# Wide filler products and mask products placed between the groups of relative products

**Trace summary.** How to read it: one execution, slowest core, us unless ns; L and a number is a source line. 1 busy time by engine, 2 the same in 40 slices (tenths; PEclk the granted TensorE clock), 3 DMA queues, 4 the chain that set the end, 5 groups by cost and what they waited for, 6 DMA issues and landing times. The chain is left out here.

```text
span 319.2 us, 5116 instructions; the slowest of 8 cores (313.7 to 319.4 us)
## 1 busy us (share of the span) xinstructions
PE 235.4 (74%) x1712; PEld 187.2 (59%) x1712; DVE 224.4 (70%) x545; ACT 179.6 (56%) x397; POOL 112.0 (35%) x152
## 2 busy tenths in 40 slices
PE   0498894379999999301576526889998279999996
PEld 0498892268888887201322103548798147888875
DVE  5599877957678678688379996673661353878772
ACT  1228792047777998642499728645362116875750
POOL 9783031400355752741675310076900000011311
PEclk9999999869999999655599955895899575999999
DMA  3989880400000000000489515300001200530001
GB/s 92 289 213 157 117 265 3 97 8 0 0 2 0 3 0 1 2 0 13 71 232 306 35 29 71 46 2 2 0 2 37 35 1 1 164 105 0 0 0 33
DMA packets 40661, 19.44 MB, mean 61 GB/s; under 512 B 28820, under 2 KB 37116, under 8 KB 40332
## 3 DMA queue, kind: packets, MB, share of 16 engines
q1 hardware_dynamic: 40156, 18.99, 27.2%
q10 hardware_dynamic: 480, 0.13, 0.2%
HBM read 17.99 MB, written 1.13 MB: 60 GB/s over the span
## 5 line engine op out<-in xcount | busy, mean ns | idle before, releaser
L613 PEld LDWEIGHTS banks<-values,c_t 128*128 128x128 f32 x256 | 33.8, 193 | 6.3 <-DVE c_t L419 1.9
L597 PE MATMUL banks<-q_masked,k_pad 128*128 128x256 f32 x128 | 36.7, 414 | 0.0
L1577 POOL TENSOR_TENSOR KT<-KT,stage_xt 128x512 f32<-128x512 f32 x6 | 7.8, 1293 | 74.7 <-DVE stage_xt L1606 74.7
L613 PE MATMUL banks<-values,c_t 128*128 128x68 f32 x256 | 32.7, 270 | 1.1 <-DVE c_t L419 1.0
L419 DVE TENSOR_TENSOR c_t<-banks,decay 128x512 f32<-128x512 f32 x32 | 22.1, 691 | 13.7 <-ACT decay L690 6.0
L1655 ACT ACTIVATE W_raw<-banks,b_cols 128x512 f32<-128x512 f32 x32 | 21.1, 684 | 10.5 <-PE banks L1677 9.5
L690 ACT ACTIVATE decay<-banks 128x512 f32<-128x512 f32 x32 | 18.9, 595 | 13.4 <-PE banks L604 13.1
L254 POOL TENSOR_TENSOR values<-C,value_mean 64x1024 f32<-64x1024 f32 x8 | 15.5, 1936 | 28.7 <-DVE value_mean L324 28.0
L597 PEld LDWEIGHTS banks<-q_masked,k_pad 128*128 128x128 f32 x128 | 23.7, 205 | 2.6 <-issue 0.3
L568 PE MATMUL banks<-gate_w,C 128*128 128x16 f32 x64 | 14.3, 372 | 12.0 <-DMA C<-in_ctx_t_dram 12.0
L568 PEld LDWEIGHTS banks<-gate_w,C 128*128 128x128 f32 x64 | 14.2, 332 | 12.0 <-issue 12.0
(11 more groups left out here) (336 smaller groups left out, 647.5 us busy)
## 6 DMA issues: line engine op xcount, KB each, us to landing
X<-in_x_dram SPq DMA_DIRECT2D x4, 512.0 KB, 9.1
C<-in_ctx_t_dram SPq DMA_DIRECT2D x4, 512.0 KB, 9.9
k_pad<-in_ctx_t_dram SPq DMA_DIRECT2D x4, 512.0 KB, 10.3
C<-in_ctx_v_dram SPq DMA_DIRECT2D x4, 512.0 KB, 9.0
W_raw<-in_W_dram SPq DMA_DIRECT2D x1, 2048.0 KB, 10.2
C<-weight_dram SPq DMA_DIRECT2D x2, 1024.0 KB, 7.6
pos_right<-pos_dram SPq DMA_DIRECT2D x12, 64.0 KB
CT<-in_ctx_t_dram SPq DMA_DIRECT2D x1, 256.0 KB, 2.9
```

What stands on the lines that cost most here:

```text
L597: ins = pe.matmul(banks[n % SCORE_BANKS].rearrange("p (k c s) -> p k c s", k=MASKS, c=2)[:, :, c, :], m.k_pad[:, 2 * n + c].rearrange("p r ...
L613: ins = pe.matmul(banks[6 + n % 2][:, 4 * W * k:4 * W * (k + 1)], m.c_t[n % 2][:, P * k:P * (k + 1)], tile[:, k], start=True, stop=True)
```

**Starting point.**

- median of 3 executions: 319.84 us (318.38 to 324.87)
- the profiled execution: 322.15 us
- its span on the slowest core (core 5): 319.4 us
- spans of the 8 cores: 313.7 to 319.4 us
- mean granted TensorE clock of that core: 0.872
- TensorE busy: 235.4 us (74%), 1712 products
- VectorE busy: 224.4 us (70%)
- ScalarE busy: 179.6 us (56%)
- GpSimd busy: 112.0 us (35%)

**Reference program.**

```python
q = proj(query, Wq, bq); k = proj(key, Wk, bk); v = proj(value, Wv, bv)   # 16 heads of 8
A = jnp.einsum('bhtd,bhsd->bhts', q, k)
Brel = jnp.einsum('bhtd,tsd->bhts', q, pos_k)
scores = (A + Brel) / math.sqrt(DK)
m = mask[:, None, :, :] == 0
scores = jnp.where(m, neg, scores)
attn = jax.nn.softmax(scores, axis=-1)
attn = jnp.where(m, 0.0, attn)
x = jnp.einsum('bhts,bhsd->bhtd', attn, v)
x = x + jnp.einsum('bhts,tsd->bhtd', attn, pos_v)
```

**Modification.** Ahead of each of the first four groups of relative products stand two wide products whose result is not read; they write the bank that the group is about to fill. Ahead of each of the last four groups stand one such product and one mask product of tile 0 or 1. The mask products of tiles 0 and 1 so move from behind the relative products to between them; those of tiles 2 and 3 stay where they were.

```diff
             for n in range(8):
                 reach(pe, rl.out[n % 4], n // 4)
+                stay_warm(2 if n < 4 else 1, rel_bank[n % 4])
+                if n == 4:
+                    pe.wait_ge(sm.masked, 1)
+                if n >= 4:
+                    mask_half(n // 2 - 2, n % 2)
                 for k in range(8):
...
-        def mask_keys(u):
-            pe.wait_ge(sm.strips, 16 * (u + 1))
-            for j in (2 * u, 2 * u + 1):
-                mask = m.mask_add[:, j, :].unsqueeze(1).to_broadcast([P, 8, S])
-                for half in range(2):
-                    pe.matmul(scores[j][:, 512 * half:512 * (half + 1)].rearrange("p (h s) -> p h s", s=S), m.ident_bf[:, :], mask, start=False, stop=False)
+        def mask_half(j, half):
+            pe.wait_ge(sm.strips, 16 * (j // 2 + 1))
+            mask = m.mask_add[:, j, :].unsqueeze(1).to_broadcast([P, 8, S])
+            pe.matmul(scores[j][:, 512 * half:512 * (half + 1)].rearrange("p (h s) -> p h s", s=S), m.ident_bf[:, :], mask, start=False, stop=False)
...
         scores_of(0)
         relative()
-        pe.wait_ge(sm.masked, 1)
-        mask_keys(0)
         for r in range(4):
             pe.wait_ge(rl.out[r], 2)
         add(0)
         add(1)
         scores_of(1)
-        mask_keys(1)
+        for j in (2, 3):
+            for half in range(2):
+                mask_half(j, half)
         add(2)
```

**After the run.** The kernel now needs 2.2% more time.

The changed kernel takes 327.25 us (median of 4, 324.19 to 327.97), the kernel before 319.51 us (median of 4): a ratio of 1.0219, interval 1.0175 to 1.0262. The ratio and its interval are worked out from the executions in the chip's faster state alone and stand for 7.0 us, while the medians are 7.7 us apart. The 2% line lies inside the interval, so it is slower for certain and slower by over 2% only probably.

A forecast was written before the change was run, and what follows sets the result against it. The prediction took TensorE as the gapless chain of waits where the change acts; with a held clock, 2.7 - 0.8 - 1.7 + 0.8 = about +1.0 us, about +6 us with it lost; forecast 320.9 us, range 318.0 to 324.8 us.

The forecast's parts named there:

- a held clock: Relative stage through first two adds: granted clock stays at 1.0; sum about +1.0 us, taken as likelier than not.
- its own case of +6 us: Same stage: the clock is lost all the same, the 12 wide products cost 5.3 us; about +6 us in all.
- a third of TensorE's time dense is likelier to hold the clock than not: Relative groups: two wide products a group make a third of TensorE's time dense, likelier than not holding the clock.
- the first two adds: Behind the relative products: with a held clock they take 2 x 1.78 us, not 5.26 us, giving back 1.7 us.
- 12 wide products cost about 0.23 us each at full clock: Ahead of the relative groups: 12 added wide products cost about 2.7 us if the clock holds, 5.3 us if not.
- the relative products don't follow the clock: Relative groups: copies came every 0.88 us ahead of and behind the fall, so a held clock doesn't shorten 7.14 us.
- The lost cover of the last copy: Ahead of the first add: moved masks no longer hide VectorE's last copy, so the add waits about 0.8 us.
- The four moved masks: Mask products of tiles 0 and 1, moved between the relative groups: a held clock gives back 0.8 us on them.

**Why the prediction was wrong.**

The forecast was 320.9 us, range 318.0 to 324.8 us, within 2%; measured were 327.25 us. Its bottleneck was right: TensorE is the chain there, and nearly all of the loss lies in one stage, from the first filler or relative product to the end of the second add: 13.27 us before and 20.18 us now, 6.9 us more, as the mean of 8 cores. The forecast summed +1.0 us with a held clock, named +6 us for a lost one, and took the held one as likelier; its range ended below its own case of +6 us. Two steps failed.

**The step "a third of TensorE's time dense is likelier to hold the clock than not" failed.** On 7 of the 8 cores the granted clock went from 1.0 to 0.5 amid the groups, between 5.7 and 8.4 us behind the stage's start, where it had been 2.1 to 3.4 us before. On the eighth it held through the groups and fell as the adds began. The stretch at 0.5 was moved and grew, from a mean of 7.7 to 11.1 us. The forecast had the first two adds fall to 2 x 1.78 = 3.56 us; they rose from a mean of 4.31 to 5.92 us, 1.6 us lost. It had counted 1.7 us gained, from the 5.26 us of the slowest core, though on six of the eight cores the adds took about 4 us: on the mean only 0.75 us was there to be had. The wide products run at the lower clock cost another 1.25 us (14.26 us from the stage's start to the first add on the mean, 13.01 us on the core that held the clock; 8.97 us before).

**The step "12 wide products cost about 0.23 us each at full clock" left out the change between kinds of product.** In one block ahead of the relative products, 12 of them did cost 2.70 us. Between the groups, each group lost about 0.2 us more, found from group times of 1.52 us with two wide products and 0.88 us with none: 0.1 us because its 16 relative products took 0.98 us and not 0.88 us, and about 0.1 us at the wide ones. Over 8 groups that is 1.6 us. Fillers of 64 columns at the same places, with an eighth of the work, still made the way to the adds 2.15 us longer.

What was right: the relative products don't follow the clock, so holding it can't shorten their 7.14 us (without fillers their groups came every 0.88 us on both sides of the clock's fall; they take 0.98 us a group at 1.0 and 1.00 us at 0.5 with wide products ahead of them). The lost cover of the last copy was forecast at 0.8 us and measured 0.86 us. The four moved masks do give back 0.97 us where the clock holds (1.82 us to 4 x 0.213 us), for 0.8 us forecast; it held for all four on one core only.

The sum on means, against before: fillers' own time at full clock +2.56 us (12 x 0.213), changes between kinds +1.6, the uncovered copy +0.86, masks at full clock -0.97, wide products that ran at the lower clock after all +1.25, the two adds +1.6: +6.9 us. The split is an estimate worked out from the cores of one execution; the whole was measured. That the forecast's case of a lost clock, +6 us, lies near this is in part chance: it had 5.3 us for the fillers' own time, most of which ran at full clock, and neither the changes between kinds nor longer adds.

The main cause of the slower time is the 12 fillers spread between the groups: 2.56 us of their own time, 1.6 us of changes between kinds, and a low-clock stretch that grew and moved onto the adds. With them alone, the masks left in place, the mean stage grew by 5.5 us and the kernel by 1.34% (4.3 us); added to the kernel with its masks moved, they cost another 3.5 us of the stage. With the masks moved alone the stage grew by 3.4 us and the kernel by 1.07% (3.4 us); added to the fillers, the move cost 1.4 us of the stage. In either order the fillers are the larger part of the stage; by the kernels' times alone, whose intervals overlap, the two are not told apart. The move cost 1.70 us on the way to the adds, for the uncovered copy and four changes between kinds, and 1.71 us in the adds, which no longer had wide products ahead of them: four fillers put there took the adds from 6.02 back to 4.29 us. The two parts sum to 8.9 us, more than the 6.9 us of the whole, as they share four changes between kinds, about 0.8 us, and one or more of the four masks run at full clock once the fillers are there; the rest of the difference was not taken apart.

That the fillers were too few is not the reason. With 28 fillers and not 12 the clock stayed at 1.0 on all cores through all groups, and the stage was 21.77 us, longer than 20.18 us; the kernel took 326.99 us, no better than 327.25 us beyond the noise. To hold the clock over products that don't need it costs more than the work behind them can return: at full clock the two adds would fall by 0.75 us on the mean, from 4.31 to 3.56 us, and the four masks by 0.97 us, 1.7 us together, while 12 fillers take 2.56 us even before any change between kinds. In one block ahead of the groups they left the kernel 1.0 us slower than before (0 to 2.1 us).

What stays open is why the clock falls around the first add even behind the groups with 28 fillers (from 15.9 to 16.8 us behind the stage's start on all 8 cores of that kernel; the wait for the last copy runs from 15.6 to 16.5 us), and whether that wait has part in it. What makes the change between kinds of product cost 0.2 us is open too. No run filled that wait together with these groups.

**What to carry to other kernels.**

Before spending filler products on the clock, look whether the products in the low stretch follow it: if their pace is the same at both levels, only what stands behind them can gain, and that is the ceiling of the whole idea, read on every core and not on the slowest alone. Products of another shape put between small ones cost their own time and a change there and back, here 0.2 us, so if they are needed at all, keep them in one block. Work that can be moved forward may be covering a copy or keeping TensorE densely busy ahead of a stage that does follow the clock; count both before moving it.

**What the runs showed of the hardware that was not expected.**

- TensorE's granted clock fell from 1.0 to 0.5 (2.4 to 1.2 GHz) while the engine was 100% busy, in products of 48 x 64: in the kernel before, the windows of 0.90 us ahead of the fall and of 0.40 us behind it are both full. The Trainium skill (TensorE: Matmul & The Clock Gate, "What's actually happening") gives the low level to an idle TensorE and the high one to a busy one. The two levels agree with the rows here; the fall does not, as it came behind 6.9 us of unbroken work on the slowest core of the changed kernel (6.89 of 6.89 us busy from the stage's start), so a busy share read off the profile did not tell which level would be granted.
- The pace of the small relative products was 0.88 us for 16 at either level.
- A change from products on a part of the array to full-width ones and back costs 0.2 us at either level: 0.21 us at full clock (0.54 + 0.98 us for a group with two wide products, less 0.88 and 0.43 us) and 0.24 us at the lower one (0.54 + 0.43 + 1.00 us, less 0.88 and 0.85 us).
- The cores of one execution lose the clock at different points of the same stage: 5.7 to 13.0 us behind its start in the changed kernel. Their stages were 18.45 to 21.13 us long, so a stage read on one core and set against another can be off by over 2 us.
